# GpSimd's order of copies and the ring of edge-sum buffers in the two edge passes of a graph layer

### What is the reference?

```python
def _gcn_conv(x, W, b, src, dst, ew, n_nodes):
    ...
    norm = dinv[src2] * ew2 * dinv[dst2]
    msg = xw[src2] * norm[:, None]
    out = jax.ops.segment_sum(msg, dst2, num_segments=n_nodes)   # the edge sums
    return out + b
...
def _L0_mix_ref(x, ...):
    k = jax.nn.softmax(k, axis=1)                     # over all nodes
    context = jnp.einsum('bnhd,bnhv->bhdv', k, v)     # x^T exp(k), then projected
    ...
xn = _layernorm(x, axis=-1)
x = x + _L0_gnn_ref(xn, ...) + _L0_mix_ref(xn[None], ...)[0]
x = x + _L0_ffn_ref(_layernorm(x, axis=-1)[None], ...)[0]
```

### Which lines change?

Both edge passes get a ring of four `comb` buffers; ScalarE's copy of tile t waits for the scatter of tile t-4, no longer t-2. The scatters still wait for one another. In the key pass GpSimd copies the norm's factors (three tiles ahead) before the scatter and no longer waits there for TensorE's sums (`g_p`) but for `en_r`; the column of divisors is copied after the gather, two tiles ahead, in a step of its own with its own semaphore, on which TensorE's sums now wait. Two semaphores that nothing waits on become one.

```diff
--- before.py
+++ after.py
@@ -165,7 +165,7 @@
 
         info_all, dv_all, dd_all, st_all, std_all = sb("info_all", [P, TILES, INFO]), sb("dv_all", [P, TILES, ROWS]), sb("dd_all", [P, TILES, ROWS]), sb("st_all", [P, TILES, 3 * ROWS]), sb("std_all", [P, TILES, ROWS])
 
-        carried_pool, carried_dve = sem("carried_pool"), sem("carried_dve")
+        carried_pool = carried_dve = sem("carried")
 
         def pool_waits_done(pool):
 
@@ -824,13 +824,13 @@
             xg = ring2("xg", 4, [P, 2, D])
             msg_hi, msg_lo = ring2("msg_hi", 2, [P, 2, D], f32r), ring2("msg_lo", 2, [P, 2, D], f32r)
             same, cnt, rowf, rowi = ring2("same", 2, [P, 2, 2 * P], f32r), sb2("cnt", [P, 2]), ring2("rowf", 2, [P, 2]), ring2("rowi", 4, [P, 2], i32)
-            comb = ring2("comb", 2, [P, 2, HW])
+            comb = ring2("comb", 4, [P, 2, HW])
             pK, pE = ps2("pK", [P, 2, TILE]), ps2("pE", [P, 2, TILE])
             pG, pC = ps2("pG", [P, 2, TILE]), ps2("pC", [P, 2, D])
 
             x_in = sems("k_x_in", 4)
             tile_out, g_in = sems("k_tile_out", 2), sems("k_g_in", 4)
-            hi_r, lo_r, xb0_r, xb1_r, st_r = sem("k_hi_r"), sem("k_lo_r"), sem("k_xb0_r"), sem("k_xb1_r"), sem("k_st_r")
+            hi_r, lo_r, xb0_r, xb1_r, std_r, st_r = sem("k_hi_r"), sem("k_lo_r"), sem("k_xb0_r"), sem("k_xb1_r"), sem("k_std_r"), sem("k_st_r")
             k_p, max_steps, max_r, e_r, eT_p, en_r, g_p, g_r = (sem(n) for n in (
                 "k_p", "max_steps", "max_r", "e_r", "eT_p", "en_r", "g_p", "g_r"))
             info_r, roots_r, same_r, row_steps1, row_r, mhi_r, mlo_r, comb_p, comb_r, scattered, init = (sem(n) for n in (
@@ -896,11 +896,17 @@
                         return
                     after(pool, xb0_r, a.t - 3)
                     after(pool, xb1_r, a.t - 3)
+                    after(pool, en_r, a.t - 3)
+                    pool_waits_done(pool)
+                    pool.tensor_copy(roots[a.u][:, :], of_pair(st_all, a.t)).then_inc(roots_r, 1)
+
+                def of_divisors(a):
+
+                    if not a.live():
+                        return
                     after(pool, g_p, a.t - 3)
                     pool_waits_done(pool)
-                    pool.tensor_copy(roots[a.u][:, :], of_pair(st_all, a.t))
-
-                    pool.tensor_copy(xt[a.u][:, :, D], of_pair(std_all, a.t)).then_inc(roots_r, 1)
+                    pool.tensor_copy(xt[a.u][:, :, D], of_pair(std_all, a.t)).then_inc(std_r, 1)
 
                 def scatters(a):
                     if not a.live():
@@ -912,17 +918,18 @@
                     pool_waits_done(pool)
                     for c in range(2):
                         where = bass.IndirectOffsetOnAxis(rowi[a.u][:, c:c + 1], 0)
-                        pool.indirect_dma_start(h1_d[:, :], where, comb[a.b][:, c, :], None, compute_op=ALU.add).then_inc(scattered, 16)
+                        pool.indirect_dma_start(h1_d[:, :], where, comb[a.u][:, c, :], None, compute_op=ALU.add).then_inc(scattered, 16)
 
                 def step(a):
+                    of_roots(a.ahead(3))
                     scatters(a.ahead(-1))
                     gathers(a.ahead(3))
-                    of_roots(a.ahead(3))
+                    of_divisors(a.ahead(2))
                     of_edges(a.ahead(4))
 
                 for u in range(4):
                     of_edges(At(0, u))
-                for b in range(2):
+                for b in range(4):
                     pool.memset(comb[b][:, :, :], 0.0)
                 pool.memset(kmax[1][:, :], -1e30).then_inc(init, 1)
                 for u in range(3):
@@ -930,6 +937,8 @@
                 pool.wait_ge(st_r, 1)
                 for u in range(3):
                     of_roots(At(0, u))
+                for u in range(2):
+                    of_divisors(At(0, u))
                 walk(pool, step)
                 scatters(At(24, 1))
                 pool.wait_ge(scattered, 32 * TILES)
@@ -1040,6 +1049,7 @@
                     if not a.live():
                         return
                     pe.wait_ge(en_r, a.t + 1)
+                    pe.wait_ge(std_r, a.t + 1)
                     after(pe, g_r, a.t)
                     for c in range(2):
                         for r in range(ROWS):
@@ -1128,8 +1138,8 @@
 
                 def take_sums(a):
                     act.wait_ge(comb_p, a.t + 1)
-                    after(act, scattered, 32 * (a.t - 1))
-                    a_.activation(comb[a.b][:, :, 0:D], pC[:, :, :], ACT.Copy).then_inc(comb_r, 1)
+                    after(act, scattered, 32 * (a.t - 3))
+                    a_.activation(comb[a.u][:, :, 0:D], pC[:, :, :], ACT.Copy).then_inc(comb_r, 1)
 
                 def step(a):
                     exps(a)
@@ -1160,7 +1170,7 @@
             xg = ring3("xg", 4, [P, 2, HW])
             msg_hi, msg_lo = ring3("msg_hi", 2, [P, 2, D], f32r), ring3("msg_lo", 2, [P, 2, D], f32r)
             same, rowi = ring3("same", 2, [P, 2, 2 * P], f32r), ring3("rowi", 4, [P, 2], i32)
-            comb = ring3("comb", 2, [P, 2, D])
+            comb = ring3("comb", 4, [P, 2, D])
             rinv, gmean, ctxn, ctxT, ctxb, wM = sb3("rinv", [P, 2]), sb3("gmean", [P, 2]), sb3("ctxn", [P, 2, D]), sb3("ctxT", [P, 2, D]), sb3("ctxb", [P, 2, D]), sb3("wM", [P, 2, D])
             c_dve, c_pe, wM_r = sem("c_dve"), sem("c_pe"), sem("wM_r")
             pH, pC = ps3("pH", [P, TILE]), ps3("pC", [P, 2, D])
@@ -1251,7 +1261,7 @@
                     pool_waits_done(pool)
                     for c in range(2):
                         where = bass.IndirectOffsetOnAxis(rowi[a.u][:, c:c + 1], 0)
-                        pool.indirect_dma_start(agg2_d[:, :], where, comb[a.b][:, c, :], None, compute_op=ALU.add).then_inc(scattered, 16)
+                        pool.indirect_dma_start(agg2_d[:, :], where, comb[a.u][:, c, :], None, compute_op=ALU.add).then_inc(scattered, 16)
 
                 def of_degrees(a):
                     if not a.live():
@@ -1494,8 +1504,8 @@
 
                 def take_sums(a):
                     act.wait_ge(comb_p, a.t + 1)
-                    after(act, scattered, 32 * (a.t - 1))
-                    a_.activation(comb[a.b][:, :, :], pC[:, :, :], ACT.Copy).then_inc(comb_r, 1)
+                    after(act, scattered, 32 * (a.t - 3))
+                    a_.activation(comb[a.u][:, :, :], pC[:, :, :], ACT.Copy).then_inc(comb_r, 1)
 
                 def step(a):
                     act.wait_ge(hpre_r, a.t + 1)
```

### What did one profiled run look like?

One profiled execution on the slowest core, in us unless ns is written; L12 is line 12 of the kernel. 1 busy time (PEld: TensorE's weight loads), 2 busy tenths in 40 slices (PEclk: granted clock), 3 DMA queues, 4 the chain that ended last, 5 costly groups with the idle time before them and its releaser, 6 DMA issues. The chain is left out here.

```text
span 3237.1 us, 66914 instructions
## 1 busy us (share of the span) xinstructions
PE 3049.8 (94%) x16330; PEld 2565.2 (79%) x16330; DVE 2721.3 (84%) x6957; ACT 2305.1 (71%) x4221; POOL 2243.4 (69%) x2580
## 2 busy tenths in 40 slices
PE   7869999999799999999979999999999979999998
PEld 4558888888688888888868888888888867777777
DVE  8979999999587777777758888888888779999997
ACT  0047777777577777777748888888888767777776
POOL 0037677777677787787757777777777667777776
PEclk9979999999899999999989999999999989999999
DMA  1049999999799999999979999999999767777775
GB/s 55 4 170 334 325 332 325 329 332 330 259 275 265 269 273 274 272 267 270 268 198 260 276 279 276 278 279 275 281 278 279 192 246 247 247 252 246 247 247 180
DMA packets 351014, 832.63 MB, mean 257 GB/s; under 512 B 46588, under 2 KB 174653, under 8 KB 350967
## 3 DMA queue, kind: packets, MB, share of 16 engines
q1 hardware_dynamic: 269431, 727.56, 65.2%
q0 software_dynamic: 81536, 104.53, 18.1%
HBM read 468.45 MB, written 363.47 MB: 257 GB/s over the span
## 5 line engine op out<-in xcount | busy, mean ns | idle before, releaser
L1589 POOL TENSOR_TENSOR f_x2b<-f_x,ffnb_row 128x256 f32<-128x256 f32 x392 | 357.4, 941 | 134.5 <-issue 72.1
L1254 POOL DMA_INDIRECT agg_d<-m_comb,m_rowi x196 | 319.4, 1630 | 145.6 <-DMA agg_d<-m_comb,m_rowi 58.2
L609 POOL TENSOR_TENSOR g_roots<-g_ve,minus_half 128x8 f32<-128x8 f32 x98 | 187.3, 1912 | 327.0 <-DVE g_ve L686 327.0
L915 POOL DMA_INDIRECT h_d<-k_comb,k_rowi x196 | 314.8, 1606 | 124.5 <-ACT k_comb L1132 38.7
L1046 PE MATMUL k_pG<-k_xt,k_en 128*128 128x257 f32 x1568 | 362.9, 383 | 22.1 <-ACT k_en L1126 21.1
L1687 PE MATMUL f_pA<-wabsT,f_absx 128*128 128x256 f32 x1568 | 370.1, 379 | 0.0
L1046 PEld LDWEIGHTS k_pG<-k_xt,k_en 128*128 128x128 f32 x1568 | 291.8, 189 | 88.8 <-ACT k_en L1126 33.8
L1687 PEld LDWEIGHTS f_pA<-wabsT,f_absx 128*128 128x128 f32 x1568 | 297.3, 190 | 41.7
L207 PE MATMUL g_pPQ<-wpq_hi,g_xTh 128*128 128x512 f32 x784 | 315.6, 403 | 0.0
L207 PE MATMUL g_pPQ<-wpq_hi,g_xTl 128*128 128x512 f32 x784 | 309.2, 394 | 0.0
L207 PE MATMUL g_pPQ<-wpq_lo,g_xTh 128*128 128x512 f32 x784 | 307.1, 392 | 0.0
(11 more groups left out here) (275 smaller groups left out, 9661.9 us busy)
## 6 DMA issues: line engine op xcount, KB each, us to landing
h_d<-g_h SPq DMA_DIRECT2D x98, 528.0 KB, 4.5
m_h<-h_d SPq DMA_DIRECT2D x98, 528.0 KB, 6.1
g_xt<-in_x SPq DMA_DIRECT2D x98, 512.0 KB, 6.0
xT_d<-g_xTf SPq DMA_DIRECT2D x98, 512.0 KB, 6.6
q_d<-g_qs SPq DMA_DIRECT2D x98, 512.0 KB, 4.5
k_xTf<-xT_d SPq DMA_DIRECT2D x98, 512.0 KB
k_xt<-in_x SPq DMA_DIRECT2D x98, 512.0 KB
agg_d<-k_xb SPq DMA_DIRECT2D x98, 512.0 KB, 5.3
```

The source lines that it names most:

```text
L609: pool.tensor_tensor(roots[a.u][:, 0:2 * ROWS], ve[a.u][:, :], minus_half[:, :], ALU.pow).then_inc(root_r, 1)
L915: pool.indirect_dma_start(h1_d[:, :], where, comb[a.b][:, c, :], None, compute_op=ALU.add).then_inc(scattered, 16)
L1254: pool.indirect_dma_start(agg2_d[:, :], where, comb[a.b][:, c, :], None, compute_op=ALU.add).then_inc(scattered, 16)
L1589: last = pool.tensor_tensor(x2b[a.b][:, r, :], x2[a.u][:, r, :], ffnb_row[:, :], ALU.add)
```

### How fast was the old version?

| what | value |
| --- | --- |
| time, median of 3 runs (lowest to highest) | 3238.07 us (3236.35 to 3238.24) |
| profiled execution: its time, its span | 3238.8 us, 3237.1 us |
| TensorE busy, share of the span | 3049.8 us, 94% |
| VectorE busy | 2721.3 us, 84% |
| ScalarE busy | 2305.1 us, 71% |
| GpSimd busy | 2243.4 us, 69% |
| scatter of the key pass (GpSimd, L915) | 196 times, mean 1606 ns |
| gather of the key pass (GpSimd, L892) | 196 times, mean 1338 ns |
| `en` of the key pass (ScalarE, L1126) | 4 a tile, mean 480 ns |
| idle time of GpSimd before L915 | 124.5 us |

### What did the forecast say?

The prediction took GpSimd's chain of scatters as the pace: 3238 us before, - 4 for quieter DMA and fewer collisions, + 2 for a later chain start, giving 3236 us, no change; range 3217 to 3249 us.

### Faster or slower?

Slower: a run takes 0.56% more time than it did.

| | time before | time after | ratio, 95% interval |
| --- | --- | --- | --- |
| median (lowest to highest) | 3238.26 us (3233.19 to 3240.43) | 3253.18 us (3249.12 to 3265.2) | 1.0056 (1.0043 to 1.0068) |

The kernel became 15 us slower. The changed kernel's times spread over 16 us, and the execution that was traced is at their upper end (3265.2 us, span 3263.5 us), so the trace shows 26 us where the medians show 15.

A forecast was written before the change was run, and what follows sets the result against it.

The forecast's parts named there:

- GpSimd's chain of scatters is the real pace: Key pass: scatters every 8.27 us, set by issue, landing and issue again, running a tile behind ScalarE's copy.
- a deeper ring tied to this chain gives 0 to 8 us back: Ring of four: 0 to 8 us back from quieter DMA at the end and phases that collide less; -4 in the sum.
- the first scatters start about 2 us later for the wait on `en`: Start of the scatter chain: first scatters also wait for en, 4 x 0.48 us, so about 2 us later.
- the split copy costs an estimated 0 to 10 us over 98 tiles: GpSimd's split copy puts another wait ahead of the scatter, an estimated 0 to 10 us over 98 tiles.
- the kernel would take about 3218 us if the copy held the chain up: Strongest other side: copy into comb holds up the scatters, TensorE's idle time goes, about 3218 us; faster given 0.33.
- the mixing pass gains nothing: Mixing pass: TensorE is busy for all 815 us of the stretch, so the deeper ring buys nothing.

The follow-up runs named there:

- the wait of a ring of three: Changed kernel with four buffers, but in the key pass ScalarE's copy of tile t waits for the scatter of tile t-3; 3253.84 us, before 3238.13.
- the loads held: Changed kernel plus one wait: SyncE's key-pass bulk loads for tile t begin only once the scatter of tile t-7 has landed; 3262.67 us, before 3238.13.

### Why was the prediction wrong?

**What the change cost.** The rings of four in the key pass made the kernel slower. With both rings alone it took 3268.20 us against 3238.13, with GpSimd's new order alone 3243.22, with both 3253.18 against 3238.26. The mixing pass took the same time to 0.1 us, so all of it lies in the key pass. There the scatters form a serial chain: each waits for the one before to land. A tile of that chain was 3.52 us of issue (GpSimd makes the descriptors), 3.73 of landing (until the last part has arrived) and 1.03 of response (until the next scatter starts), 8.28 us in all; after, it was 3.56 + 4.02 + 0.95 = 8.53. In the traced execution the 26.1 us between the last scatters (1664.64 and 1690.70) are 19.7 us of this longer spacing, 3.4 us of a later first scatter, and 3.0 us by which the pass began later. That execution is the slowest of the eight; the medians differ by 15 us.

**Why the landing got longer.** With two buffers ScalarE's copy was released by the same landing as the next scatter, and through it TensorE and SyncE's loads kept step with the scatters, that is, came at the same moment of each scatter. With four, they ran ahead, the scatter lagging some 19 us behind its copy, and then followed the gathers. In every kernel that kept step and moved all its bytes the landing was 3.73 to 3.79 us, with a lag of 8.7 to 9.7 us at tile 40; in those that had lost it and used the ring in full, 3.99 to 4.18 us, with a lag of 17 to 19 us. A kernel with four buffers in which a memset on GpSimd tied the others to its step again had 3.73 us and took 3240.36 us against 3239.27. The memset also delayed the gathers, but that is not what did it: with a small operation in its place, which delayed them as much (2.3 us, not 2.4) without restoring the step, the landing stayed at 3.99 us.

**What the landing competes with.** When 0.5 MB a tile was taken off SyncE's queue (one of its loads brought 8 of 128 partitions, so that the keys were wrong), with rings of four, the landing fell to 2.64 us and the kernel to 3204.49 us. The Trainium skill, "DMA: Bandwidth & Descriptors", section "SWDGE vs HWDGE vs iDMA", says that each DMA engine goes round-robin between the queues that GpSimd's descriptors and the others feed; this trace agrees so far as fewer bytes on one queue shortened the landing on the other. The packets in the traces fit this. While a scatter landed, SyncE's queue moved 113 to 119 GB/s in the kernels that kept step, 126 to 135 in those that did not, and 10 with the bytes taken off. In bytes a landing this is 0.424 MB before (3.73 us), 0.530 after, and 0.027 with the bytes taken off (2.64 us); a straight line through the first and the last gives 4.02 us for 0.530 MB, an estimate that meets the measured 4.02. A longer landing catches more bytes by itself, so the bytes alone prove nothing; the rate is less open to that. It parts the two groups, but does not order the kernels within a group: with both rings alone it was 126 GB/s and the landing 4.18 us, in the changed kernel 132 and 4.02.

How the lost step brings more traffic into the landing is less certain. In the kernel before the load of `xt` was issued 5 to 6 us after a scatter's start in 70 of 72 tiles, in the changed kernel in 18 of 72, the rest from 3 to 9 us. Over six traces (before, after, rings alone, order alone, the wait of a ring of three, the loads held) the landing was 3.44 us in tiles where that load came 2 to 4 us after the scatter's start, 3.75 at 4.8 to 5.2, 4.54 at 5.6 to 6.4, and 4.9 later than that. That is a correlation. The one run meant to move the loads back, by a wait for an earlier scatter ahead of them, did not move them, so this last link is not shown.

**The steps of the prediction.**

- That GpSimd's chain of scatters is the real pace, and ScalarE's wait on `comb` a symptom: right. It was read from a start 0.25 us after a copy's end, where a real release took 0.93 us, and the count of tiles confirms it: the scatter was 9 to 10 us behind its copy. The removed wait, 163.1 us, came back as 97.1 us on gathered rows, and as 153.6 us on the norm factors with the rings alone.
- That a deeper ring tied to this chain gives 0 to 8 us back, from quieter DMA and phases that collide less, a term of -4 us in the sum: this step failed, by its sign. The phases collided more. The landing, a term of the chain itself, was taken as fixed or shrinking, and grew by 0.29 us a tile, 19.7 us of longer spacing in the traced execution.
- That the first scatters start about 2 us later for the wait on `en`: right. The first scatter came 3.88 us after its copy, no longer 1.45 us, so 2.4 us later. Two more buffers to clear took another 1.0 us.
- That the split copy costs an estimated 0 to 10 us over 98 tiles, named but left out of the sum, which reads 3238 - 4 + 2: on the chain it cost nothing. With the new order alone scatters came every 8.28 us, as before, and the kernel took 5 us more, 2.4 of them the later start. With rings of four the new order even gave back 15 us; the wait of 153.6 us for norm factors copied behind the gathers was no longer there.
- That the kernel would take about 3218 us if the copy held the chain up: it did not hold it up. What frees TensorE is a shorter landing: with that, it was never idle and the scatters came every 7.87 us.
- That the mixing pass gains nothing, as TensorE is always busy: right. Its first and last scatters are 879.7 us apart in both kernels.

### What carries over to other kernels?

Before making a ring deeper, find what sets the pace behind the wait that it removes; if that is a chain of transfers on another queue, the wait only moves. Such a wait can also be what keeps bulk transfers at a good moment of the chain: losing it lengthened each link by 0.29 us in the traced execution. Split the chain into issue, landing and response, and look at what shares the DMA engines during the landing; taking bytes away from there was worth 49 us against the changed kernel here.

### What did the runs show of the hardware?

- The landing of a scatter with addition is elastic: with 3.52 to 3.56 us of issue each time it took 2.64 us with 10 GB/s on SyncE's queue meanwhile, 3.73 to 3.79 with 113 to 119, and 3.87 to 4.18 with 126 to 135.
- GpSimd and VectorE hold each other up. Beside a memset of 128 x 800 on GpSimd, in every tile of the key pass, a VectorE subtraction of 128 x 2 took 1.17 us in the mean, not 0.19, and the negation of 128 x 2 ahead of it 1.24 us, not 0.22; the memset took 1.36 us in the mean, and 0.76 in its first execution. The Trainium skill, "GPSIMD Engine Reference", section "Key points", names contention on the shared SBUF interfaces for VectorE instructions in a 2-port perf mode or with two SBUF inputs. The subtraction has two inputs, but the negation has one and ends 0.01 us before it at 1400 us, so the trace does not show that the two inputs were the reason.
- GpSimd took 1.41 to 1.54 us for a power of two columns in the key pass, where four columns took 1.02 us (median) in the feed-forward pass.
- TensorE's clock fell from 2.4 to 1.2 GHz for 3.4 us seven times in the changed kernel's key pass. Each fall began during an idle stretch of TensorE of 2.0 to 2.9 us or within 1.5 us of its end; five other idle stretches of 1.6 to 2.5 us had no fall. In the kernel before, and with the rings alone, TensorE was never idle for over 1.5 us between 870 and 1655 us, and the clock stayed at 2.4 GHz there.
